# An embedding tower: first ids loaded wide and cast in place, other PSUM banks around unit 1, and a reordered last unit

**Profiler page.** How to read it: one execution, slowest core, us unless ns; L and a number is a source line. 1 busy time by engine, 2 the same in 40 slices (tenths; PEclk the granted TensorE clock), 3 DMA queues, 4 the chain that set the end, 5 groups by cost and what they waited for, 6 DMA issues and landing times.

```text
span 426.9 us, 15066 instructions
## 1 busy us (share of the span) xinstructions
PE 384.3 (90%) x6516; PEld 216.1 (51%) x6516; DVE 230.6 (54%) x717; ACT 166.6 (39%) x264; POOL 277.2 (65%) x748
## 2 busy tenths in 40 slices
PE   0677868999959999999999999999999999888998
PEld 0343434555535555555545555566445554555576
DVE  2999999863445987006258987007158982001000
ACT  4347576322128425230354425230354425131222
POOL 6888889854548888556578988555588988300000
PEclk9999999999997999999999999999999999999999
DMA  5953941300107781100077721011077111034510
GB/s 178 381 156 100 302 119 38 73 19 15 20 18 140 161 267 44 20 18 17 17 139 154 227 69 47 16 21 18 18 148 170 28 21 23 14 56 97 96 49 0
DMA packets 38236, 37.51 MB, mean 88 GB/s; under 512 B 13781, under 2 KB 26903, under 8 KB 38042
## 3 DMA queue, kind: packets, MB, share of 16 engines
q1 hardware_dynamic: 31594, 29.04, 27.0%
q0 software_dynamic: 6144, 6.30, 7.2%
q10 hardware_dynamic: 432, 1.21, 0.8%
HBM read 28.45 MB, written 8.09 MB: 86 GB/s over the span
## 4 chain that ended last, share of the span: by engine, by line
PE 76%; DVE 14%; issue 4%; ACT 3%; DMA 2%; DVEq 0%
PE sel_ps L511 40%; PE tower_ps L555 13%; DVE onehot L458 10%; PE gram_ps L540 10%; PE tower_ps L565 6%; PE gat_ps L525 3%; PE tower_ps L511 3%; DVE tabs L446 2%; ACT vecs L321 2%; PE tower_ps L574 2%; DVE work L441 2%; DMA ids_wide<-ids_scratch 1%; DMA ids_scratch<-sel_f 1%; DMA sel_ids<-in_ids_sel_dram 1%; ACT tabs L314 0%
## 5 line engine op out<-in xcount | busy, mean ns | idle before, releaser
L458 DVE TENSOR_SCALAR onehot<-ids_wide,row_ids 128x512 bf16<-128x512 f16 x688 | 202.0, 365 | 99.1 <-PE sel_ps L511 80.5
L511 PE MATMUL sel_ps<-onehot,tabs 128*64 128x512 bf16 x1968 | 224.9, 385 | 31.7 <-DVE onehot L458 16.2
L284 POOL DMA_INDIRECT rows<-in_tbl_dram,gat_ids x192 | 195.2, 1017 | 75.7 <-PE gram_ps L540 54.8
L511 PEld LDWEIGHTS sel_ps<-onehot,tabs 128*64 128x64 bf16 x1968 | 117.7, 111 | 133.6 <-issue 36.5
L321 ACT COPY vecs<-sel_ps 64x256 f32<-64x256 f32 x152 | 92.1, 606 | 102.7 <-PE sel_ps L511 58.4
L280 POOL MEMSET spare<- 128x1 f32 x548 | 81.8, 149 | 20.6
L555 PE MATMUL tower_ps<-work,w_sb 128*128 128x512 f32 (+1 forms) x160 | 59.4, 516 | 0.0
L540 PEld LDWEIGHTS gram_ps<-vecs 64*32 64x32 f32 x4096 | 38.9, 105 | 29.8 <-issue 27.0
L540 PE MATMUL gram_ps<-vecs 64*32 64x32 f32 x4096 | 43.9, 201 | 8.1 <-issue 7.1
L555 PEld LDWEIGHTS tower_ps<-work,w_sb 128*128 128x128 f32 x160 | 28.9, 190 | 18.6 <-issue 16.6
L465 DVE COPY work<-gram_ps 128x512 f32<-128x512 f32 x8 | 5.2, 688 | 56.6 <-PE gram_ps L540 56.6
(11 more groups left out here) (16 smaller groups left out, 41.4 us busy)
## 6 DMA issues: line engine op xcount, KB each, us to landing
ids_wide<-ids_scratch SPq DMA_DIRECT2D x40, 256.0 KB
rows<-in_tbl_dram,gat_ids POOLq DMA_INDIRECT x192
products<-work SPq DMA_DIRECT2D x12, 248.0 KB
products<-work SPq DMA_DIRECT2D x24, 120.0 KB
work<-in_packed_dram SPq DMA_DIRECT2D x5, 512.0 KB
work<-products SPq DMA_DIRECT2D x9, 256.0 KB
work<-in_packed_dram SPq DMA_DIRECT2D x3, 640.0 KB
work<-in_packed_dram ACTq DMA_DIRECT2D x2, 512.0 KB
```

What stands on the lines that cost most here:

```text
L284: nc.gpsimd.indirect_dma_start(out=rows[:, r, k, h, :], out_offset=None, in_=tables[GATHERED[k]], in_offset=bass.IndirectOffsetOnAxis(ap=g ...
L458: last = nc.vector.tensor_scalar(onehot[:, n % RING, c - c0, :], ids_wide[:, k, :], row_ids[chunks[k]][:, c:c + 1], None, ALU.is_equal)
L511: last[at] = nc.tensor.matmul(sel_bank(u, g)[DIM * at:DIM * at + DIM, :], tabs[:, first_chunk[k] + c, part, :], onehot[:, piece_no(u, g, h ...
```

**Old kernel.**

- median of 3 runs: 427.69 us (427.45 to 428.54)
- the profiled execution's own time: 428.72 us
- span of the profiled execution: 426.9 us, mean granted TensorE clock 0.992
- TensorE busy: 384.3 us (90%)
- VectorE busy: 230.6 us (54%)
- ScalarE busy: 166.6 us (39%)
- GpSimd busy: 277.2 us (65%)
- chain that ended last: TensorE 76%, VectorE 14%, issue 4%, ScalarE 3%, DMA 2%

**Computes.**

```python
e = jnp.stack([tbl_0[ids[:, 0]], ..., tbl_31[ids[:, 31]]], axis=1)   # (2048, 32, 64)
gram = jnp.einsum('bnd,bmd->bnm', e, e)
rows, cols = jnp.triu_indices(32, k=1)
z = gram[:, rows, cols]
h = jnp.concatenate([z, dense_ctx], axis=1)                          # (2048, 512)
h = jnp.maximum(h @ W_top1 + b_top1, 0.0)                            # 512
h = jnp.maximum(h @ W_top2 + b_top2, 0.0)                            # 256
y = h @ W_top3                                                       # 1
```

**Modification.** Three things are changed. (1) The ids of unit 0's first pair of fields are a new input, loaded as int32 broadcast to all partitions into memory that `h1` uses later, and cast to f16 by VectorE; the broadcast load of that pair from DRAM scratch is dropped for unit 0, and VectorE's first instructions are put in another order. (2) The pairs 4 and 5 of unit 1 are accumulated in the two banks of `gat_ps`, pair 4 and pair 5 are selected without a wait for ScalarE's emptying of `sel_ps`, and the halves stand elsewhere among the gram chunks of unit 0's second round; the waits of the turns and of pairs 6 and 7 follow from that. (3) In the last unit, layer 1 of the unit before runs whole between the chunks of the first round, layers 2 and 3 between and after the chunks of the second round; half of the last round's stores to DRAM are issued by ScalarE. The gates of the gathers (`BEHIND`) are shifted by a few places.

```diff
@@ -41,15 +41,15 @@
 MOVES = 3 * Q
 
 NEAR_SPACERS, SPACERS = 1, 3
-NEAR_SPACED = range(48, 62)
+NEAR_SPACED = range(48, 63)
 
 BEHIND = {48: (0, 0, 0), 50: (0, 0, 1), 52: (0, 0, 2), 54: (0, 0, 3),
-          56: (0, 1, 0), 58: (0, 1, 1), 60: (0, 1, 2), 62: (0, 1, 3),
-          90: (1, 0, 0), 92: (1, 0, 1), 94: (1, 0, 2), 96: (1, 0, 3),
-          102: (1, 1, 0), 103: (1, 1, 1), 105: (1, 1, 2), 106: (1, 1, 3),
-          139: (2, 0, 0), 141: (2, 0, 1), 143: (2, 0, 2), 145: (2, 0, 3),
-          151: (2, 1, 0), 152: (2, 1, 1), 154: (2, 1, 2), 155: (2, 1, 3),
-          189: (3, 0, 0), 190: (3, 0, 1), 191: (3, 0, 2)}
+          57: (0, 1, 0), 59: (0, 1, 1), 61: (0, 1, 2), 63: (0, 1, 3),
+          87: (1, 0, 0), 89: (1, 0, 1), 91: (1, 0, 2), 93: (1, 0, 3),
+          99: (1, 1, 0), 100: (1, 1, 1), 102: (1, 1, 2), 103: (1, 1, 3),
+          137: (2, 0, 0), 139: (2, 0, 1), 141: (2, 0, 2), 143: (2, 0, 3),
+          149: (2, 1, 0), 150: (2, 1, 1), 152: (2, 1, 2), 153: (2, 1, 3),
+          187: (3, 0, 0), 189: (3, 0, 1), 191: (3, 0, 2)}
 
 
 def sel_no(u, g):
@@ -74,7 +74,7 @@
     return n * (2 * FIELDS - 1 - n) // 2 + m - n - 1
 
 
-def dlrm_tower_kernel(nc, chunks, ctx_t, ids_gat, ids_sel, tables, packed, w1, b1, w2, b2, w3, out):
+def dlrm_tower_kernel(nc, chunks, ctx_t, ids_gat, ids_first, ids_sel, tables, packed, w1, b1, w2, b2, w3, out):
     first_chunk = [sum(chunks[:k]) for k in range(N_SEL)]
     halves = [((0, c // 2), (c // 2, c)) for c in chunks]
     half_most = max(b - a for h in halves for a, b in h)
@@ -114,6 +114,8 @@
         b1_sb = sb("b1_sb", [P, J1], F32)
         b2_sb = sb("b2_sb", [P, J2], F32)
         h1 = sb("h1", [P, J1, UNIT], F32)
+
+        first_ids = h1[:, 0:WIDE, :].bitcast(I32)
         h2 = sb("h2", [P, J2, UNIT], F32)
         spare = sb("spare", [P, 1], F32)
         y = [sb(f"y{b}", [1, UNIT], F32) for b in range(2)]
@@ -128,7 +130,9 @@
                     for u in range(UNITS)]
 
         gat_ids_in = [sem(f"gat_ids_in{i}") for i in range(2)]
+        first_ids_in = sem("first_ids_in")
         sel_ids_in = sem("sel_ids_in")
+        first_ids_cast = sem("first_ids_cast")
         sel_f16_ready = sem("sel_f16_ready")
         scratch_out = sem("scratch_out")
         wide_in = [sem(f"wide_in{w}") for w in range(N_SEL // WIDE)]
@@ -152,6 +156,7 @@
         gram_full = sem("gram_full")
         gram_emptied = sem("gram_emptied")
         products_out = sem("products_out")
+        last_rows_out = sem("last_rows_out")
         z_in = [sem(f"z_in{b}") for b in range(2)]
         h1_full = sem("h1_full")
         h1_ready = sem("h1_ready")
@@ -163,7 +168,24 @@
 
         def sel_bank(u, g):
 
-            return tower_ps[:, g - 2, :] if u == 1 and g in (2, 3) else sel_ps[:, sel_no(u, g) % 2, :]
+
+            if u == 1 and g in (2, 3):
+                return tower_ps[:, g - 2, :]
+            if u == 1 and g in (4, 5):
+                return gat_ps[:, g - 4, :]
+            return sel_ps[:, sel_no(u, g) % 2, :]
+
+        def rows_out(queue, done, u, s, of, to):
+
+            g = products[u][0:FIELDS * G_PITCH, :].rearrange("(n t) x -> n t x", t=G_PITCH)
+            half = FIELDS // 2
+            low, high = slice(32 * s, 32 * s + half), slice(32 * s + half, 32 * s + 32)
+            queue.dma_start(g[0:half, 1:FIELDS, to], gram_sb[low, 1:FIELDS, of]).then_inc(done, 16)
+            queue.dma_start(g[half:, half + 1:FIELDS, to], gram_sb[high, half + 1:FIELDS, of]).then_inc(done, 16)
+            queue.dma_start(g[half:, FIELDS:FIELDS + half - 1, to], gram_sb[high, 0:half - 1, of]).then_inc(done, 16)
+
+        def round_rows_out(queue, done, r, s):
+            rows_out(queue, done, LAST, s, slice(64 * r, 64 * r + 64), slice(HALF * r + 64 * s, HALF * r + 64 * s + 64))
 
         block = ctx.enter_context(nc.Block())
 
@@ -183,17 +205,6 @@
                              ids_scratch[u, WIDE * w:WIDE * w + WIDE, :].partition_broadcast(P))\
                   .then_inc(wide_in[w], 16)
 
...
             def rows_back(v):
 
                 u, x0, width = PASSES[v]
@@ -201,7 +212,11 @@
                 if v > 0:
                     sp.wait_ge(h1_full, J1 * min(v, LAST))
                 sp.dma_start(z[P - CTX:P, Q - 1, at], ctx_t[:, UNIT * u + x0:UNIT * u + x0 + width]).then_inc(z_in[v % 2], 16)
-                sp.wait_ge(products_out, 16 * MOVES * (v + 1))
+                if v <= LAST:
+                    sp.wait_ge(products_out, 16 * MOVES * (v + 1))
+                else:
+                    sp.wait_ge(products_out, 16 * (MOVES * v + MOVES // 2))
+                    sp.wait_ge(last_rows_out, 16 * (MOVES // 2))
                 for q in range(Q):
                     diagonals = products[u][q + 1:q + 1 + FIELDS * (G_PITCH + 1), at]\
                         .rearrange("(n t) x -> n t x", t=G_PITCH + 1)[:, 0:4 * Q:4, :]
@@ -218,18 +233,19 @@
                 sp.dma_start(out[UNIT * u + x0:UNIT * u + x0 + width, :].rearrange("s a -> a s"), y[v % 2][:, 0:width])\
                   .then_inc(y_out[v % 2], 16)
 
+            sp.dma_start(first_ids, ids_first.partition_broadcast(P)).then_inc(first_ids_in, 16)
             first = ROUNDS * 2 * N_GAT
             sp.dma_start(gat_ids[:, 0:first], ids_gat[:, 0:first]).then_inc(gat_ids_in[0], 16)
             sp.wait_ge(sel_f16_ready, 1)
             sp.dma_start(ids_scratch.rearrange("u k x -> (u k x)").rearrange("(p x) -> p x", p=P), sel_f16[:])\
               .then_inc(scratch_out, 16)
             sp.wait_ge(scratch_out, 16)
-            load_wide(0, 0)
+            load_wide(0, 1)
             load_stage(2)
-            load_wide(0, 1)
+            load_wide(0, 2)
             load_stage(3)
             sp.dma_start(gat_ids[:, first:], ids_gat[:, first:]).then_inc(gat_ids_in[1], 16)
-            for w in range(2, N_SEL // WIDE):
+            for w in range(3, N_SEL // WIDE):
                 load_wide(0, w)
             for g in range(STAGE_SLOTS, N_PAIRS):
                 load_stage(g)
@@ -243,7 +259,7 @@
                     load_wide(u + 1, w)
                 sp.wait_ge(gram_emptied, 2 * emptied_no(u + 1, 0, 0))
                 for s in range(Q):
-                    rows_out(u, s, slice(0, P), slice(P * s, P * s + P))
+                    rows_out(sp, products_out, u, s, slice(0, P), slice(P * s, P * s + P))
                 rows_back(u)
                 if u > 0:
                     store(u - 1)
@@ -252,8 +268,9 @@
                     sp.wait_ge(gram_emptied, 2 * emptied_no(LAST, 1, 0))
                 else:
                     sp.wait_ge(gram_emptied, 2 * emptied_no(LAST + 1, 0, 0))
-                for s in range(Q):
-                    rows_out(LAST, s, slice(64 * r, 64 * r + 64), slice(HALF * r + 64 * s, HALF * r + 64 * s + 64))
+
+                for s in range(Q if r == 0 else Q // 2):
+                    round_rows_out(sp, products_out, r, s)
                 rows_back(LAST + r)
             store(LAST - 1)
             store(LAST)
@@ -389,15 +406,11 @@
                     act.wait_ge(w_in, 16 * 5)
                 else:
                     layer1(u - 1, 0)
-                    if u < LAST:
-                        layer1(u - 1, 1)
+                    layer1(u - 1, 1)
                 gram(u, 0, 0, (0, 1))
                 if u > 0:
-                    if u < LAST:
-                        layer1(u - 1, 2)
-                        layer1(u - 1, 3)
-                    else:
-                        layer1(u - 1, 1)
+                    layer1(u - 1, 2)
+                    layer1(u - 1, 3)
                 if u == 0:
                     for x in range(N_TURNS):
                         gathered(u, 1, x)
@@ -405,12 +418,15 @@
                 if u > 0:
                     for x in range(N_TURNS):
                         gathered(u, 1, x)
-                if u == LAST:
-                    layer1(u - 1, 2)
                 gram(u, 1, 0, (0, 1) if u < LAST else (0,))
                 if u == LAST:
-                    layer1(u - 1, 3)
+                    layer2(u - 1, (0,))
                     gram(u, 1, 1, (0,))
+                    layer2(u - 1, (1,))
+                    act.wait_ge(gram_emptied, 2 * emptied_no(LAST + 1, 0, 0))
+                    round_rows_out(act, last_rows_out, 1, 2)
+                    layer3(u - 1)
+                    round_rows_out(act, last_rows_out, 1, 3)
                 else:
                     if u > 0:
                         layer2(u - 1, (0,))
@@ -420,8 +436,6 @@
                     if u > 0:
                         layer2(u - 1, (1,))
                     selected(u + 1, 1)
-            layer2(LAST - 1)
-            layer3(LAST - 1)
             for v in (LAST, LAST + 1):
                 for j in range(J1):
                     layer1(v, j)
@@ -432,7 +446,10 @@
         def _(dve):
             dve.wait_ge(sel_ids_in, 16)
             nc.vector.tensor_copy(sel_f16[:], sel_ids[:]).then_inc(sel_f16_ready, 1)
+            dve.wait_ge(first_ids_in, 16)
```

(72 more changed lines are left out.)

**Estimate beforehand.** Each stretch had its own limit: VectorE at the start, TensorE's wait and lower clock at the passage, TensorE's work in the last unit. Gains 0.4 + 5.1 + 3.0 = 8.5 us gave 419.2 us, range 416.0 to 423.0 us.

**Outcome.** New time over old: 0.9898, so faster.

The change made the kernel faster by about one per cent: 423.45 us (421.89 to 424.39, 6 runs) against 427.57 us (426.69 to 428.61, 6 runs), ratio 0.9898 with a 95% interval of 0.9872 to 0.9925. That is 4.1 us where 8.5 us was forecast. The two profiled executions lie 6.2 us apart (spans of 426.9 and 420.7 us), because the one of before is slower than its median and the one of after faster; the experiments show where such differences arise.

What follows compares the result with a forecast made beforehand.

Steps and rivals of the forecast that it cites:

- the first term: Start stage: direct id loading lets VectorE begin near 6 us, but the ring then holds it; only 0.4 us gained.
- The passage, forecast -5.1 us: Passage to unit 1: other banks remove TensorE's 2.54 us wait and the clock holds, saving 2.6 us more; 5.1 us gained.
- The last unit, forecast -3.0 us: Last unit: whole blocks between gram chunks leave 37.5 us of TensorE work, 4 us less; 1 us given back, 3 kept.
- the 19.2 us forecast: Last unit, round 0: TensorE's count for this round, with whole 3.63 us blocks between chunks leaving no holes.
- 14 us and one microsecond of holes: Last unit: 14 us counted for round 1 with layers 2 and 3, plus one more microsecond of holes.
- The feared give-back: Last unit: layer 1 may wait for later products and ScalarE issues stores when it must evict; 1 us lost.
- The forecast's slower case: Last unit: late products make both final passes wait some 6 us each; without passage gain about 431 us; slower 0.03.

**Why the prediction failed.**

It failed in size: 4.1 us were gained and 8.5 us forecast. The two large gains came, each smaller than forecast. What failed above all is the first term, a gain of 0.4 us at the start that was a loss of 2.4 to 3 us in the traces; the size of the other two was too high by 1.1 us (passage) and by 0.5 to 1.7 us (last unit).

**The start, forecast -0.4 us, was +2.7 us by the medians.** With the old start and everything else changed the kernel took 420.78 us instead of 423.45 us, with executions from 420.29 to 425.54 us against 421.89 to 424.39 us, and in the traces VectorE's stage ended 2.4 us earlier. The forecast saw that TensorE's slow first matmuls would hold the ring of four one-hot pieces, but took that hold to cost no more than the time won. It did not read on: VectorE works in program order, and the change puts pair 1's one-hots, which need a free piece, ahead of the low part of pair 1 and the remainder of pair 2, which need none. VectorE therefore stood still for 3.17 us (15.0 to 18.15 us) with 2.4 us of work behind the wait that could have run in it, in a stage where nearly all its time is on the path. With the two table steps put first the stall was 0.36 us and the start 2.6 us shorter; this reordered start alone on the kernel before took 427.01 us against 427.77 us (not clear of noise). So neither the 0.5 MB load in front of the others nor the cast, 0.69 us where 1.1 us was estimated, made the loss. The load did cost something: the ids for the scratch trip were cast at 5.89 us instead of 3.25 us.

**Part of the start's loss is the clock.** After VectorE's late work TensorE was idle from 28.1 to 31.05 us, 2.9 us instead of 1.8 us, and from 32.1 us the granted clock stood at half, 1.2 instead of 2.4 GHz, for 3.4 us; VectorE's lag behind the kernel before grew from 1.8 to 3.0 us across it. The reordered start had such a fall in one trace (idle 2.84 us, start stage 73.21 us) and not in the other (idle 2.89 us, 72.02 us). By an estimate, 3.4 us at half clock lower the mean clock of 421 us by 0.004; all six executions of the change had a mean of 0.992 or 0.996, so each had such a fall somewhere, and with the old start put back three of four had 1.000. Where the falls of an execution lie is known for the traced ones alone.

**The passage, forecast -5.1 us, was -4.0 us by the medians.** Alone it took 423.89 us against 427.93 us; in the traces the stretch was 5.0 us shorter alone and 6.8 us in the whole change. The forecast added a wait of 2.54 us and 2.6 us of slow matmuls. The wait for ScalarE's first copies went away, as forecast; with other banks the copies run beside TensorE. That is what the Trainium skill, Perfetto Trace Analysis, section Matmuls, advises: independent groups should rotate through PSUM banks so that emptying one overlaps the next. The traces agree, 2.54 us of wait before and none after.

The clock's part came back only in some executions. The forecast expected a full clock once the wait was gone. But without the wait the clock still fell behind holes of 1.72 and 1.99 us inside the gram chunk before it, and 24 matmuls then took 4.37 instead of 2.71 us, 1.7 us of the 2.6 us; it did not fall behind holes of 1.45 us. So the wait was not needed for the fall. That the wait had no part is not shown: in the kernel before the clock fell at 126.1 us, 2.8 us after the hole began and inside the wait, and with 16 transposes put into the wait five of ten executions kept a mean clock of 1.000, against none of 27 of the kernel before. In time these transposes brought nothing (428.25 against 427.93 us): in their trace the passage was 2.1 us shorter, and 1.6 us were lost again between 201 and 208 us, mostly at a hole of 1.13 us in a gram chunk of unit 1. Nor were the two executions of the passage alone that kept the clock any faster (423.87 and 423.89 us). Why 5.0 us in the stretch became 4.0 us in the medians, and what a fall costs in the whole time, stays open.

**The last unit, forecast -3.0 us, was -1.3 to -2.0 us in the traces.** The whole layer-1 blocks and the chunks of the first round came out at the 19.2 us forecast, without holes. The second round with layers 2 and 3 took 16.5 us, from 378.33 to 394.85 us, where 14 us and one microsecond of holes were allowed: the holes of 0.44, 0.69 and 0.42 us in its gram chunks stayed, with half blocks of 1.91 us between them, and the blocks and chunks themselves took 15.0 us. The feared give-back was 0.4 us, not 1: ScalarE's issuing of six stores delayed the first eviction of layer 1 so that the first final pass took 12.14 instead of 11.72 us. The products were back in time. Alone, with the later gates of the gathers, this part took 425.23 us against 427.77 us; 2.0 us of the traced difference is in the last unit, and the rest where only the gates differ.

By the medians the parts add up: -4.0 for the passage, -2.5 for the last unit and its gates, +2.7 for the start make -3.8 us, against the measured -4.1 us. With executions of one kernel some 2 us apart, part of that agreement is luck. The main cause of the measured gain is the passage, 4.0 us alone; the largest part of the missing 4.4 us is the start, 3.1 us from the forecast -0.4 to +2.7 us, and its cause is VectorE's order, with the stall of 3.17 us and the longer idle time of TensorE that follows.

The forecast's slower case, about 431 us, does not follow from its own terms: two waits of 6 us against the 3.4 us of gains that are left without the passage make 436.3 us. The forecast time does not rest on it.

**What to carry to other kernels.**

When work is moved to the front of an in-order engine, look at what the next instruction there waits for and what stands behind it: a wait for a ring of few buffers belongs behind all work that needs no buffer. Here 2.4 us of work that needed no buffer stood behind a wait of 3.17 us.

Before a stretch at the lower clock is booked on the idle time just before it, look at the earlier ones: here a hole ahead of the wait was enough for a fall by itself, and the change removed only the wait. Compare the mean granted clock of all executions too, not of the traced one alone. And compare stretches over several traces before a difference is booked on a change: single executions of one kernel differed here by 2 us and more.

**What the runs showed of the hardware.**

TensorE's granted clock fell behind short idle times: at the passage to 0.50 behind holes of 1.99 us and 1.72 us, and it stayed at 1.00 behind holes of 1.45 us in two traces; at the start to 0.50 behind idle times of 2.93 and 2.84 us, but not behind one of 2.89 us in a third trace. So the length of one idle time does not decide by itself, and what does is open. The low stretches measured 3.4 us, and 6.8 us in the kernel before.

At the start TensorE ran slowly although the records grant it 1.00: pairs of matmuls (two at a time, 512 columns) began 0.43 us apart until 16.8 us before, and until 18.3 us after, and about half as far apart from then on. With the old start the slow pace ended anywhere from 16.8 to 19.3 us in the traces, so this end is not an effect of the change. The Trainium skill, TensorE: Matmul & The Clock Gate, section "Wait — 56ns, not 53.3ns?", gives 426.7 ns from start to start at 512 columns for 1.2 GHz; the pace in the trace agrees with it, the recorded clock does not.

The holes in gram chunks (many small matmuls) appear mostly behind short blocks (in before's last unit behind 1.91 us blocks) and are absent behind the blocks of 3.63 us in after's last unit; but the kernel whose wait was filled with transposes has one of 1.13 us behind a block of 3.96 us. What TensorE waits for in them the profile does not show, and it was not tried.
